# Three mixing matrices from f16 halves in place of float32 products

## The edit

The three 8 x 1024 kernels and the 8 x 32 biases are each split into two f16 halves, at slots 20, 21 and 22: ScalarE copies the high half, VectorE subtracts it from the float32 value. VectorE writes the transposed attention as two f16 halves instead of one float32 tile. TensorE then forms each product as three f16 products (high with high, high with low, low with high) into the same PSUM area, and waits for the split of the layer's kernel. `passes` is the helper that the large products use already.

```diff
@@ -221,13 +221,15 @@
     b0 = Room(nc, at)
     h.h1, h.h2 = b0.take("mlp_h1", [P, 3, P], F32), b0.take("mlp_h2", [P, 3, P], F32)
     h.att = b0.take("att", [P, 3, C], F32)
-    h.attT = b0.take("attT", [P, P], F32)
+    h.attT = [b0.take(f"attT_{s}", [P, P], F16) for s in ("high", "low")]
     h.top = b0.take("att_top", [P, 3], F32)
     h.total = b0.take("att_total", [P, 3], F32)
     h.mixw = b0.take("mix_weights", [P, C * C], F32)
     h.mixbk = b0.take("mix_biases", [P, C], F32)
     h.mixed = [b0.take(f"mixed_{s}", [P, C * C], F16) for s in ("high", "low")]
     h.mixedb = b0.take("mixed_bias", [P, 3, C], F32)
+    h.mixw16 = [b0.take(f"mix_weights_{s}", [P, C * C], F16) for s in ("high", "low")]
+    h.mixbk16 = [b0.take(f"mix_biases_{s}", [P, C], F16) for s in ("high", "low")]
     assert b0.at <= at + SLOTS * 4096
 
     c0 = Room(nc, at)
@@ -281,6 +283,7 @@
 FILL_AT = {**PREP_AT, **LATE_AT}
 FILL = {name: k for k, name in enumerate(FILL_AT)}
 PLACE_AT = {0: 45, 1: 61}
+KERNELS_AT = (20, 21, 22)
 DOWN_AT = {1: 83, 0: 98}
 
 
@@ -429,6 +432,7 @@
         s_hh1, s_hl1 = sem("s_hh1"), sem("s_hl1")
         s_full, s_free, s_high = sem("s_full"), sem("s_free"), sem("s_high")
         s_att, s_exp, s_dve = sem("s_att"), sem("s_exp"), sem("s_dve")
+        s_kh, s_kl, s_ath = sem("s_kh"), sem("s_kl"), sem("s_ath")
         s_mixout, s_biasout = sem("s_mixout"), sem("s_biasout")
         s_tin, s_sum, s_q = sem("s_tin"), sem("s_sum"), sem("s_q")
         s_placed = [sem("s_placed_dve"), sem("s_placed_act")]
@@ -504,6 +508,9 @@
             if m < 2:
                 return [h.wt[:, 0:1024], h.wt[0:OH - P, 1024:2048]]
             return [h.wd[:, :]]
+
+        def kernel_rows(l):
+            return slice(C * l, C * l + HK)
 
         def mix_area(g):
             return aux[:, 512 * g:512 * g + 512]
@@ -800,6 +807,11 @@
                     for l in range(3):
                         ins = nc.scalar.activation(h.h2[:, l, :], aux[:, l * P:(l + 1) * P], ACT.Gelu, bias=h.mb1[:, l:l + 1])
                     ins.then_inc(s_free, 1)
+                if slot in KERNELS_AT:
+                    at = kernel_rows(slot - KERNELS_AT[0])
+                    act.wait_ge(s_mixin, 16 * 6)
+                    nc.scalar.copy(h.mixbk16[0][at, :], h.mixbk[at, :])
+                    nc.scalar.copy(h.mixw16[0][at, :], h.mixw[at, :]).then_inc(s_kh, 1)
                 elif slot == 19:
                     act.wait_ge(s_att, 1)
                     nc.scalar.activation(h.att[:, :, 0:HK], h.att[:, :, 0:HK], ACT.Exp).then_inc(s_exp, 1)
@@ -1273,6 +1285,13 @@
                                                       op1=ALU.subtract)
 
             def prep(slot):
+                if slot in KERNELS_AT:
+                    l = slot - KERNELS_AT[0]
+                    at = kernel_rows(l)
+                    dve.wait_ge(s_kh, l + 1)
+                    nc.vector.tensor_tensor(h.mixbk16[1][at, :], h.mixbk[at, :], h.mixbk16[0][at, :], ALU.subtract)
+                    nc.vector.tensor_tensor(h.mixw16[1][at, :], h.mixw[at, :], h.mixw16[0][at, :], ALU.subtract
+                                            ).then_inc(s_kl, 1)
                 if slot == 18:
                     dve.wait_ge(s_mlp, 16 * 18)
                     full(dve, "logits")
@@ -1292,7 +1311,10 @@
                                             ).then_inc(s_free, 1)
                 elif slot == 21:
                     full(dve, "attT")
-                    nc.vector.tensor_copy(h.attT[0:3 * C, :], aux[0:3 * C, 0:P]).then_inc(s_free, 1)
+                    nc.vector.tensor_copy(h.attT[0][0:3 * C, :], aux[0:3 * C, 0:P]).then_inc(s_ath, 1)
+                    dve.wait_ge(s_ath, 1)
+                    nc.vector.tensor_tensor(h.attT[1][0:3 * C, :], aux[0:3 * C, 0:P], h.attT[0][0:3 * C, :], ALU.subtract
+                                            ).then_inc(s_free, 1)
                 elif slot in (23, 25, 27):
                     l = (slot - 23) // 2
                     dve.wait_ge(s_high, l + 1)
@@ -1660,16 +1682,17 @@
                     turns(name, [(aux[0:3 * C, 0:P], h.att[:, :, :].rearrange("p l k -> p (l k)"))])
                 elif name in ("mix0", "mix1", "mix2"):
                     l = int(name[3])
-                    at = slice(C * l, C * l + HK)
-                    pe.wait_ge(s_mixin, 16 * 6)
-                    w = h.mixw[at, :].rearrange("k (o i) -> k i o", i=C)
+                    at = kernel_rows(l)
+                    pe.wait_ge(s_kl, l + 1)
+                    w = [v[at, :].rearrange("k (o i) -> k i o", i=C) for v in h.mixw16]
                     for g in range(2):
-                        ins = matmul(mix_area(g), h.attT[at, :], w[:, 16 * g:16 * g + 16, :])
+                        ins = passes(mix_area(g), [([v[at, :] for v in h.attT], [v[:, 16 * g:16 * g + 16, :] for v in w])])
                     ins.then_inc(s_full, 1)
                 elif name in ("mixb", "mixc"):
                     for l in ((0, 1) if name == "mixb" else (2,)):
-                        at = slice(C * l, C * l + HK)
-                        ins = matmul(aux[:, 512 * (l % 2):512 * (l % 2) + C], h.attT[at, :], h.mixbk[at, :])
+                        at = kernel_rows(l)
+                        ins = passes(aux[:, 512 * (l % 2):512 * (l % 2) + C],
+                                     [([v[at, :] for v in h.attT], [v[at, :] for v in h.mixbk16])])
                     ins.then_inc(s_full, 1)
                 elif name.startswith("mean"):
                     m = int(name[4])
```

## The computation

```python
h = gelu(embedding @ W0 + b0, approximate=False)
h = gelu(h @ W1 + b1, approximate=False)
att = softmax(h @ W2 + b2, axis=-1)                        # 128 x 8
agg_w = jnp.einsum('bk,koi->boi', att, weight[..., 0])     # 128 x 32 x 32
agg_b = att @ bias_k                                       # 128 x 32
out = jnp.einsum('boi,bih->boh', agg_w, x) + agg_b[:, :, None]
```

## The kernel as it stood

| | before |
|---|---|
| median of 3 runs | 1592.17 us (1590.67 to 1592.9) |
| the profiled execution: its time, its span | 1595.96 us, 1594.0 us |
| TensorE (PE) busy | 1519.2 us, 95% |
| VectorE (DVE) busy | 659.4 us, 41% |
| ScalarE (ACT) busy | 531.0 us, 33% |
| GpSimd (POOL) busy | 725.9 us, 46% |
| chain that ended last | PE 83%, DVE 6%, ACT 5%, POOL 2% |

### Profiler output for the unedited kernel

How to read it: one execution, slowest core, us unless ns; L and a number is a source line. 1 busy time by engine, 2 the same in 40 slices (tenths; PEclk the granted TensorE clock), 3 DMA queues, 4 the chain that set the end, 5 groups by cost and what they waited for, 6 DMA issues and landing times.

```text
span 1594.0 us, 25749 instructions
## 1 busy us (share of the span) xinstructions
PE 1519.2 (95%) x10506; PEld 808.2 (51%) x10506; DVE 659.4 (41%) x1370; ACT 531.0 (33%) x910; POOL 725.9 (46%) x659
## 2 busy tenths in 40 slices
PE   6999999999999999999999999999999999989884
PEld 5554444545455454554454555555545555565641
DVE  4532113142412342511132336565463746555655
ACT  2332111131311111111142436364453645353644
POOL 2333224342343333324343447566575756564553
PEclk9999999999999999999999999999999999999986
DMA  9603205032030312307040101010111110000000
GB/s 255 185 17 108 60 14 146 15 93 65 33 105 13 113 28 68 81 30 200 1 110 1 18 1 32 17 48 16 42 24 41 33 40 16 16 22 16 15 14 34
DMA packets 107612, 87.09 MB, mean 55 GB/s; under 512 B 51152, under 2 KB 83520, under 8 KB 107495
## 3 DMA queue, kind: packets, MB, share of 16 engines
q1 hardware_dynamic: 100295, 82.47, 18.3%
q10 hardware_dynamic: 7200, 2.97, 0.7%
HBM read 57.08 MB, written 26.94 MB: 53 GB/s over the span
## 4 chain that ended last, share of the span: by engine, by line
PE 83%; DVE 6%; ACT 5%; POOL 2%; issue 1%; DMA 1%; SPq 1%; ACTq 0%; POOLq 0%; DVEq 0%
PE hidden_bank L1774 14%; PE outs_bank L1785 10%; PE outs_bank L1580 9%; PE outs_bank L1581 9%; PE outs_bank L1582 9%; PE hidden_bank L1580 7%; PE hidden_bank L1581 7%; PE hidden_bank L1582 7%; PE aux_bank L1615 4%; PE outs_bank L1870 2%; PE aux_bank L1580 1%; PE aux_bank L1582 1%; PE aux_bank L1581 1%; DVE abs_max L1410 1%; PE aux_bank L1574 1%
## 5 line engine op out<-in xcount | busy, mean ns | idle before, releaser
L1120 POOL TENSOR_TENSOR hidden_low<-hidden,hidden_high 128x512 f16<-128x512 f32 x128 | 154.1, 1204 | 485.5 <-DVE hidden_high L1553 485.5
L996 ACT ACTIVATE hidden<-hidden_bank,b 128x512 f32<-128x512 f32 x128 | 88.0, 688 | 592.7 <-PE hidden_bank L1582 592.6
L1553 DVE CAST hidden_high<-hidden 128x512 f16<-128x512 f32 x128 | 57.3, 448 | 338.2 <-ACT hidden L996 338.1
L1580 PE MATMUL hidden_bank<-condT_high,w_high 128*128 128x512 f16 x512 | 196.6, 384 | 0.6 <-POOL condT_low L1047 0.6
L1581 PE MATMUL hidden_bank<-condT_low,w_high 128*128 128x512 f16 x512 | 196.4, 384 | 0.0
L1582 PE MATMUL hidden_bank<-condT_high,w_low 128*128 128x512 f16 x512 | 196.1, 383 | 0.0
L1580 PE MATMUL outs_bank<-w_high,hidden_high 128*128 128x512 f16 x512 | 194.3, 380 | 0.0
L1581 PE MATMUL outs_bank<-w_low,hidden_high 128*128 128x512 f16 x512 | 194.1, 379 | 0.0
L1582 PE MATMUL outs_bank<-w_high,hidden_low 128*128 128x512 f16 x512 | 194.0, 379 | 0.0
L1084 POOL TENSOR_TENSOR hidden_low<-hidden,hidden_high 128x512 f16<-128x512 f32 (+3 forms) x99 | 104.2, 1053 | 180.9 <-ACT hidden_high L930 180.8
L1774 PE MATMUL hidden_bank<-condT_high,oct_gate 128*128 128x512 f16 (+3 forms) x396 | 137.8, 357 | 8.1 <-ACT b_rows L917 7.1
(11 more groups left out here) (293 smaller groups left out, 2742.3 us busy)
## 6 DMA issues: line engine op xcount, KB each, us to landing
x_between<-x SPq DMA_DIRECT2D x8, 1024.0 KB, 4.3
x<-x_between SPq DMA_DIRECT2D x8, 1024.0 KB, 5.2
out<-x SPq DMA_DIRECT2D x32, 256.0 KB, 2.0
x<-in_x SPq DMA_DIRECT2D x7, 1024.0 KB, 5.3
row_bias<-cond_bias SPq DMA_DIRECT2D x22, 256.0 KB, 3.9
stage<-in_L_ffn_inter_w SPq DMA_DIRECT2D x8, 512.0 KB, 6.5
stage<-in_L_ffn_output_w SPq DMA_DIRECT2D x8, 512.0 KB, 7.6
x_shifted<-x_padded_high SPq DMA_DIRECT2D x30, 130.0 KB, 2.6
```

The costliest lines, as they stand in the source:

```text
L996: nc.scalar.activation(h32[:, f % 2, :], hid_bank[f % 2][:, :], ACT.Gelu_apprx_tanh, bias=h.b1[:, f:f + 1], scale=1.0 / WS).then_inc(s_act ...
L1120: nc.gpsimd.tensor_tensor(hid[1][:, f % 3, :], h32[:, f % 2, :], hid[0][:, f % 3, :], ALU.subtract).then_inc(s_hl0, 1)
L1580: nc.tensor.matmul(out_ap, left[0], right[0], start=start and k == 0, stop=False)
```

## Timing with the edit

About level: a run takes 0.46% more time than it did.

| | before | after |
|---|---|---|
| median of 11 runs | 1592.90 us (1590.67 to 1596.35) | 1600.41 us (1596.18 to 1604.45) |
| ratio, 95% interval | | 1.0046 [1.0035, 1.0057] |
| the profiled execution: its time, its span | 1595.96, 1594.0 us | 1597.51, 1595.5 us |

The kernel became slower by 7.5 us, where 13 us less were forecast. By the interval the loss is between 5.6 and 9.1 us (0.0035 and 0.0057 of 1592.9).

What follows compares the result with a forecast made beforehand. TensorE was taken to bound the kernel where the change acts. Cheaper products (6.9 us) and the returning clock (6.0 us) were to save about 13 us, giving 1579.5 us, between 1575 and 1587; faster by over 0.2% with 0.94.

Steps and rivals of the forecast that it cites:

- Where it is decided: Around slots 20 to 31: TensorE's products follow without a gap, so time taken there is time off the end.
- The price of the new products: Mixing matrices on TensorE: six f16 products take 1.3 us instead of 3.61 for two float32 ones; three matrices save 6.9 us.
- The clock: Behind each matrix: the half clock does not come, 6.0 us back; rival, it falls all the same, 1585 us.
- The splits: ScalarE and VectorE: six small splits, about 1.0 and 1.2 us, fit into VectorE's waits, slots before the product needing them.
- The biases: Bias products on TensorE: 0.34 us for four records before, changing by a few tenths at most.
- The slower side: Slots 20 to 22: handshake delays hidden halves, TensorE waits some 5 us in three slots, about 1600 us; slower 0.03.
- The sum: At the three matrices: 6.9 us from the products and 6.0 us from the clock, together about 13 us.

## Afterwards

### Why the prediction was wrong

Forecast were 1579.5 us, and the kernel takes 1600.41.

- **Where it is decided: right.** The prediction said that TensorE goes from product to product without a gap where the change acts, so that its time there is time off the end. TensorE is busy for all of the 95 us around the matrices before and after.
- **The price of the new products: wrong, and the main cause.** The prediction took 0.22 us for an f16 product of 512 columns from its neighbours on the chain, 1.3 us for the six of a matrix. They took 0.86 us each, 5.23 us together, against 3.61 us for the float32 products they replaced. The neighbours read rows without gaps; these read every 32nd element. With the halves stored in reading order and nothing else changed, the six took 1.40 us, and the kernel 1580.88 us. The trace shows the two float32 products of a matrix as four records (entries of the trace) over 512 columns, and the change makes six f16 products in their place, at nearly the price of a record each: 3.61 us is 4 x 0.90, 5.23 us is 6 x 0.86 and 0.08 at the start.
- **The clock: the forecast hung on the same price.** The prediction expected the 6.0 us that the half clock behind the matrices costs to come back, since 1.3 us of f16 work over 8 rows would be too little to bring the clock down. That held where the price did: with products without gaps, 1.40 us long, the clock stayed at 1.00. But 5.23 us long, the products brought it to 0.50, and the chain went on at half pace behind each of the three for 4.8 us, 14.4 in all, where the kernel before has 3.4, 3.1 and 5.7, 12.2 in all. Instead of 6.0 us gained, 1.1 were lost.
- **The splits: right.** The small operations on ScalarE and VectorE and their handshake were to fit. With the splits of kernels and biases made and waited for, but float32 products, the kernel took 1593.63 us (ratio 1.0008 [0.9995, 1.0021]), and TensorE waited for none of them.
- **The biases: right.** They were to change by a few tenths at most; on the chain they took 0.7 us before and 0.4 after.
- **The slower side was looked for in the wrong place.** It was put at the handshake, at 1600 us; that the kernel came out at 1600.41 by another cause is chance.
- **The sum.** In the traces the three matrices cost 5.95 us more than before, and the biases 0.3 less; measured were 7.5 us, between 5.6 and 9.1 by the interval. The rest may be stretches of half clock elsewhere, which differ from run to run; no run isolated them. With the halves in reading order the same stretch of the trace became 12.6 us shorter than before, where the prediction's products and clock together made 12.9: its other terms fit once the price does.

The row of the kernel before could have told it. Its four float32 records over 512 columns took 3.61 us, 0.90 each. With the float32 operand copied into reading order, the same four took 1.91 us, 0.48 each, and the kernel 1583.97 us. Nearly half of what float32 was thought to cost was the reading order, and a change of type does not remove that. On such reading, the Trainium skill, page "SBUF — State Buffer", section "Door 1: The DMA port swizzle", says that consecutive accesses to one 16-byte line get full bandwidth, that two hits in a line are needed, and that each new line costs. The runs agree with the penalty: with the halves stored so that one element in each 16 bytes is read, a product took 0.90 us, and 64 bytes apart is no worse. They disagree with its limit: 8 bytes apart, two elements in each 16 bytes, it already took 0.45 us, double of the contiguous 0.22. The measurement decides.

### What to carry to other kernels

Before an operand's type is changed, look at the distance between its neighbours in the order in which TensorE reads them: a product's price may be taken from a neighbour on the chain only if it reads the same way. Three f16 products in place of a float32 one pay only when each of them is clearly cheaper than the records it replaces; here a strided one was not (0.86 us against 0.90, six against four). Where an operand is small and made long before, store it in reading order; here that turned 7.5 us lost into 11.3 gained, each against the kernel before measured beside it.

### What the runs showed of the hardware

- TensorE's time for an f16 moving operand of 8 x 512 by the distance of neighbours: 0.22 us at 2 bytes, 0.45 at 8, 0.90 at 16, 0.86 at 64. Float32: 0.48 us a record at 4 bytes, 0.90 at 128.
- The 64-byte products kept 0.86 us at a granted clock of 1.00 (2.4 GHz) and of 0.50 (1.2 GHz). Contiguous ones went from 0.22 to 0.43 us.
- The clock fell while TensorE was busy without a gap: in the changed kernel during the 5.23 us of products over 8 rows, and with 24 contiguous ones as well. Behind 1.40 us (f16) and 1.91 us (float32) of contiguous work over 8 rows it stayed at 1.00. With 2.80 us of f16 work over 8 rows, elements 8 bytes apart, it went both ways in one execution: 1.00 behind the first matrix, 0.50 behind the second.
- A strided source costs the other engines less: the copy of 8 x 1024 float32 values to f16 took ScalarE 1.04 us in order and 1.97 us with 128 bytes between neighbours. In groups of 4 neighbours (16 bytes together) it took 1.04 us again.
